# Four stacked graph layers: the spare products at the two batch normalisations taken out

## The diff under test

The helper `keep_running` and its three calls are taken out: 18 products ahead of the products by `W2`, 14 ahead of the first transposes of layer 2, and 16 behind the transposes of batch 1. All else stays.

```diff
@@ -1118,10 +1118,6 @@
                 nc.tensor.transpose(psO[:, 0:P], ident[:], ident[:])
             for_batches(pe, B, first_pe(pe))
 
-            def keep_running(bank, count):
-                for _ in range(count):
-                    nc.tensor.matmul(bank, AT[:, 0, HN:HN + P], AT[:, 1, HN:N], start=True, stop=True)
-
             pe.wait_ge(consts_in, 16 * NCONST)
@@ -1159,8 +1155,6 @@
             pe.wait_ge(z_ok, 4 * B + 3)
             nc.tensor.matmul(psO[:, 0:2], w3t[:], acol[:], start=True, stop=True).then_inc(wa_ps, 1)
 
-            keep_running(psS[1][:, 0:HN], 18)
-
             def l1b(k):
@@ -1228,12 +1222,9 @@
-            keep_running(psT[0][:], 14)
             c_tr(0)
             for b in range(4):
                 c_tr(b + 1)
-                if b == 0:
-                    keep_running(psS[1][:, 0:HN], 16)
                 x_tr(b)
                 h_mm(b)
```

## The program it belongs to

```python
def _batchnorm(x, gamma, beta):
    mu = jnp.mean(x, axis=0)
    var = jnp.var(x, axis=0)
    return (x - mu) * jax.lax.rsqrt(var + EPS) * gamma + beta
...
    agg = jnp.einsum('nm,bmd->bnd', A_hat, features)          # layer 1
    x = agg.reshape(-1, d)
    h = jax.nn.relu(_batchnorm(x @ W1.T + b1, g1, be1))
    out = h @ W2.T + b2
    out = _batchnorm(out, g2, be2)
...
    h = jnp.einsum('bjf,kfo->kbjo', x, W)                     # layer 2
    out = (jnp.einsum('ij,bjo->bio', adj_0, h[0]) + jnp.einsum('ij,bjo->bio', adj_1, h[1])
           + jnp.einsum('ij,bjo->bio', adj_2, h[2]))
...
x = _layernorm(x + _L1_gnn_ref(...), axis=-1)
x = _layernorm(x + _L2_gnn_ref(...), axis=-1)
```

## Where the time went without the edit

| | |
|---|---|
| median of 3 runs | 796.71 us |
| the profiled execution | 796.08 us, of it a span of 794.3 us |
| mean granted TensorE clock | 0.995 |
| TensorE busy | 752.1 us, 95% of the span |
| VectorE, ScalarE, GpSimd busy | 616.9, 571.0, 242.3 us |
| the products of `keep_running` (L1123) | 34 into psS (from 383.3 us and from 426.8 us), 14 into psT (from 416.4 us) |

### Profiler output for the unedited kernel

One profiled execution on the slowest core, in us unless ns is written; L12 is line 12 of the kernel. 1 busy time (PEld: TensorE's weight loads), 2 busy tenths in 40 slices (PEclk: granted clock), 3 DMA queues, 4 the chain that ended last, 5 costly groups with the idle time before them and its releaser, 6 DMA issues.

```text
span 794.3 us, 13225 instructions
## 1 busy us (share of the span) xinstructions
PE 752.1 (95%) x3654; PEld 558.1 (70%) x3654; DVE 616.9 (78%) x1587; ACT 571.0 (72%) x1245; POOL 242.3 (30%) x295
## 2 busy tenths in 40 slices
PE   6799999999999999999997889999899999999986
PEld 4566666767666667888545567667698888888875
DVE  3667787778777866777787978653899999999995
ACT  6868786877778684665763953561699998989884
POOL 0100000000000010000202652192458786878661
PEclk9999999999999999999999999999999999999999
DMA  8630110101000000000000000010000110110001
GB/s 291 223 106 1 54 54 0 53 0 53 0 26 26 1 0 1 0 0 1 0 1 0 0 2 1 1 53 28 27 1 14 52 44 14 53 40 27 14 28 40
DMA packets 22990, 26.44 MB, mean 33 GB/s; under 512 B 1184, under 2 KB 18848, under 8 KB 22944
## 3 DMA queue, kind: packets, MB, share of 16 engines
q1 hardware_dynamic: 22944, 25.90, 9.6%
HBM read 17.50 MB, written 4.19 MB: 27 GB/s over the span
## 4 chain that ended last, share of the span: by engine, by line
PE 37%; DVE 11%; ACT 7%; issue 5%; POOL 1%; DVEq 0%; ACTq 0%; POOLq 0%
PE psO L707 8%; PE psS L1142 7%; PE psS L1227 6%; PE psT L640 4%; PE psS L1173 3%; ACT H L1344 2%; DVE arena L829 2%; DVE arena L822 2%; ACT arena L1346 1%; PE psS L666 1%; PE psB L624 1%; PE psT L1152 1%; ACT arena L788 1%; ACT arena L730 1%; DVE bnst L1551 1%
## 5 line engine op out<-in xcount | busy, mean ns | idle before, releaser
L355 PE MATMUL psO<-arena 128*128 128x512 f32 x256 | 120.2, 593 | 0.0
L707 PE MATMUL psO<-arena 128*128 128x256 f32 x480 | 113.6, 380 | 0.7 <-ACT arena L756 0.7
L471 ACT COPY arena<-psT 128x512 f32<-128x512 f32 x128 | 68.7, 589 | 54.9 <-PE psT L339 54.7
L707 PEld LDWEIGHTS psO<-arena 128*128 128x128 f32 x480 | 87.1, 190 | 13.3 <-issue 3.8
L829 DVE CUSTOM_DVE_ANT_0 arena<-arena,G 128x1024 f32<-128x1024 f32 x64 | 95.0, 1484 | 0.0
L1003 POOL TENSOR_SCALAR negmax<-rowmax 128x1 f32<-128x1 f32 x64 | 12.7, 199 | 268.2 <-DVE rowmax L551 268.2
L545 DVE SCALAR_TENSOR_TENSOR arena<-psS,G 128x1024 f32<-128x1024 f32 x64 | 77.8, 1216 | 20.1 <-PE psS L306 19.3
L551 DVE CUSTOM_DVE_ANT_0 arena<-psS,arena 128x1024 f32<-128x1024 f32 x64 | 78.4, 1225 | 11.2 <-DVE arena L545 8.6
L730 ACT ACTIVATE arena<-arena,negmax 128x1024 f32<-128x1024 f32 x64 | 75.3, 1177 | 16.0 <-DVE negmax L829 15.8
L476 ACT ACTIVATE arena<-arena,negmax 128x1024 f32<-128x1024 f32 x64 | 74.4, 1163 | 2.9 <-POOL negmax L1003 2.9
L640 PE MATMUL psT<-ident,arena 128*128 128x128 f32 x512 | 67.4, 275 | 6.0 <-ACT arena L788 3.9
(11 more groups left out here) (201 smaller groups left out, 1513.9 us busy)
## 6 DMA issues: line engine op xcount, KB each, us to landing
arena<-xt_dram SPq DMA_DIRECT2D x8, 512.0 KB, 4.5
X<-adj_dram SPq DMA_DIRECT2D x4, 1024.0 KB, 10.8
X<-adjt_dram SPq DMA_DIRECT2D x4, 1024.0 KB, 8.2
X<-x_dram SPq DMA_DIRECT2D x8, 512.0 KB, 3.8
arena<-X SPq DMA_DIRECT2D x8, 512.0 KB, 2.9
out_dram<-arena SPq DMA_DIRECT2D x15, 256.0 KB, 2.3
out_dram<-arena SPq DMA_DIRECT2D x2, 128.0 KB, 1.8
wl2S<-wl_dram SPq DMA_DIRECT2D x1, 192.0 KB, 9.1
```

The source lines that it names most:

```text
L355: mm = nc.tensor.matmul(psO[:], hN[:, q, m, 0:C], PT[:, hq, m, :], start=(m == 0), stop=(m == NT - 1))
L707: mm = nc.tensor.matmul(o, hN[:, q, m, 0:C], PT[:, pair // 2, m, pair % 2 * 2 * P:(pair % 2 + 1) * 2 * P], start=(m == 0), stop=(m == NT - 1))
```

## A guess before measuring

Clock dips after longer TensorE idles were to outweigh the 0.9 us taken from the path: 1.7 us at the first normalisation, 0.9 lost against 0.9 gained and 1.7 at the second; 796.7 + 3.4 = 800.1 us, range 797.9 to 802.6.

## Measured

Run time stayed within half a per cent, up by 0.5%.

| | before | after |
|---|---|---|
| median | 796.5 us (6 runs, the three known before among them) | 800.46 us (6 runs) |
| ratio | | 1.005, 95% interval [1.0038, 1.0061] |
| the profiled execution, its span | 796.08 us, 794.3 us | 799.94 us, 798.1 us |
| mean granted TensorE clock | 0.995 | 0.980 |

A forecast was written before the change was run, and what follows sets the result against it.

The forecast's parts named there:

- 1.7 us net at the second: Second normalisation: slow first transposes cost 0.9 us, eating the 0.9 us gained; later transposes and products add 1.7 us.
- The first block, the 18 products ahead of the products by `W2`, delays nothing: First normalisation: block ends at 387.60 us, next real product starts at 389.20, released by ScalarE 1.6 us after it.
- A low stretch of 3.4 us at the products by `W2`, 1.7 us: First normalisation: 3.4 us at 1.2 GHz in the gapless 27.73 us chain on TensorE costs 1.7 us.
- The first transposes of layer 2 at the low pace, 0.9 us: Second normalisation: the first batch's eight transposes run at the low pace, plus 0.9 us, eating the 0.9 us gained.
- The wait for the third block, the 16 products, gone, 0.9 us gained: Second normalisation: products end at 431.54 us, next transposes' rows are ready at about 430.7; removal gains 0.8 to 0.9 us.
- The next transposes and products low for another 3.4 us, 1.7 us: From about 431 us on: another low stretch costs 1.7 us, which the vector engines behind cannot win back.
- The forecast's rival: At these idles: clock stays at 2.4 GHz or dips cost hardly anything; third block gives 0.9 us, 795.8 us; faster 0.04.

## Review

### Why the prediction was right

**The cause.** The spare products filled TensorE's idle times at the two normalisations. Without them TensorE idles for 5.80 and 5.69 us instead of 1.60 and 2.46 us, and its granted clock falls to 0.50 (1.2 GHz): for 6.8 us at the first normalisation, where the products by `W2` then take 30.23 instead of 27.73 us, and for 17 us at the second. What the change took from the path, a wait of about 1 us for the last spare block, is less than what the low clock costs. With only the 18 products ahead of the products by `W2` taken out the kernel took 798.82 us beside 796.01, ratio 1.0038 [1.0024, 1.0051]; with only the two blocks at the second normalisation taken out 797.21 us, ratio 1.0024 [1.0015, 1.0033]. With 40 transposes of the identity in place of the 18 products the granted clock stayed at 1.00 and the time was that of the kernel before, ratio 1.0007 [0.9996, 1.0018]. What the first block was worth is thus the clock that it held up, which transposes hold up too.

The Trainium skill, in "TensorE: Matmul & The Clock Gate", section "Part 1: The HAM clock gate", says that the array's clock is let through at half rate by default and that activity releases it; the granted clock of 0.50 after the idle time and 1.00 again a while after work began agrees.

**The forecast, 800.1 us, and the 800.46 us measured.** The prediction summed 1.7 us at the first normalisation and 1.7 us net at the second. The mechanism held; the sizes of the terms came out less well than their sum.

- *The first block, the 18 products ahead of the products by `W2`, delays nothing.* Right: with it the next product waited 1.60 us for ScalarE, without it 5.80 us, and in both it began 1.6 us behind the start of ScalarE's first ReLU (387.62 to 389.20 and 387.03 to 388.60 us).
- *A low stretch of 3.4 us at the products by `W2`, 1.7 us.* The mechanism was right, the size too small. The prediction took the one low stretch in the trace of before, about 3.4 us, for the length of any. After the idle time the clock was low for about 6.8 us, 1.8 of them before work began and 5.06 under the products: 2.5 us, half of the 5.06. Products on TensorE follow each other there without gaps (busy for all 6.00 us from 394 us on), so nothing of it was won back. This is the term that was mis-sized, by 0.8 us.
- *The first transposes of layer 2 at the low pace, 0.9 us.* Right: the addition behind them came 0.87 us later, relative to their start.
- *The wait for the third block, the 16 products, gone, 0.9 us gained.* Right in this trace: the lag behind the kernel before falls from 2.77 to 1.68 us, by 1.09, at the transposes that had waited for the block. As a gain by itself it is not shown: with the third block alone taken out the ratio was 0.9997 [0.9987, 1.0006]. That the clock is then low for longer and eats the gain shows in the one profiled execution only.
- *The next transposes and products low for another 3.4 us, 1.7 us.* The cost was near, 0.52 + 1.56 = 2.1 us, but the stretch was not: the clock was low from about 421 to 438 us, 17 us. That so long a stretch cost so little is luck for the forecast: for 8.2 of the 17 us TensorE was idle, waiting for VectorE, ScalarE and GpSimd. Nothing was won back behind.

That the total came within 0.4 us is partly luck too. From the first product by `W2` to layer 2's first aggregation the profiled executions lose 4.35 us, not 3.4; the spans differ by less, 3.8 us, because the profiled execution after reached that first product 0.60 us earlier, for reasons upstream of the change.

The Trainium skill, on the same page under "HAM oscillation — how this bites in real kernels", takes half of the throttled time as the penalty. Under the gapless products the trace agrees (5.06 us low, 2.5 lost); over the 17 us at the second normalisation it doesn't (half would be 8.5 us; the slow transposes and products cost 0.87 + 2.1, about 3 us), and the measurement decides: here the half counted only while other work waited for TensorE.

**The other side.** The forecast's rival was 795.8 us: the clock stays at 2.4 GHz through the idles or its dips cost hardly anything, and the wait for the third block is gained. The traces rule it out at the first normalisation: the clock was 0.50 in both profiled kernels without the 18 products, and the products by `W2` took 2.50 and 2.68 us longer there.

**What stays open.** The two blocks at the second normalisation are not worth the sum of their parts: taking out the 14 alone gave 1.0005 [0.9996, 1.0014], the 16 alone 0.9997 [0.9987, 1.0006], both 1.0024 [1.0015, 1.0033], which is only just clear of the noise. For the 14 alone the trace suggests why: the clock is back under the 16, ahead of the products that matter. For the 16 alone it doesn't: the profiled execution was the slowest of its eleven, and its clock stayed low through those products as without both blocks; why the others are faster is inferred from their mean clocks only.

### What to carry to other kernels

Products that nobody reads aren't waste by themselves: look at what TensorE does next. If a chain without gaps on TensorE follows an idle time (here 5.8 us), the clock's row tells what the idle costs, and spare work placed off the chain can keep the clock up: here 18 products or 40 transposes did, and the products were worth 2.5 to 3 us at that place. Where TensorE's work is short and waits for other engines, a low clock costs little (here about 3 us in 17), and one spare block may do for two.

### What was not expected of the hardware

- The low stretches were longer than the one in the trace of before: 3.4 us there, about 6.8 and 17 us after the change. The clock fell 2.1 to 4.4 us after TensorE's last work where TensorE was left idle (at 386.8 after 382.8 us and at 421.0 after 418.8 us with the whole change; 4.4 us at the first normalisation with only the first block out). It was back 5.0 us after TensorE took up work that then went on (388.60 to 393.66 and 433.06 to 438.0 us); in other runs here it took 3.3 to 6.0 us.
- The same code meets the low stretch at other points in other executions: the 16 products of the third block took 4.76, 4.78, 5.95 and 4.72 us in the profiled executions of four kernels that have them. The unchanged kernel varies too: in the 31 executions of it timed beside most of the experiments, the nine with a mean clock of 0.995 took 794.48 to 795.74 us, and the seven with 0.991 took 796.01 to 797.81. The Trainium skill says in "TensorE: Matmul & The Clock Gate", section "Part 1: The HAM clock gate", that the number of slow products varies from run to run of one kernel; this agrees. A length read from one trace, as the prediction's 3.4 us was, is thus one draw of several.
- Transposes held the clock as products do: 40 of them in 4.56 us, behind which the clock was 1.00 over the 14 us from 386 us on.
